# The three layers with heads 64 wide get an attention of their own, and the last of them a feed-forward that works on turned values

## What was changed

`wide_attention` takes the place of `attention` in L2a, L2x and L2f. It goes in steps n of eight heads, two units k = 0, 1. Where `by_pe` is set (L2a and L2f), TensorE puts the mask into the scores' bank with a product by the identity ahead of the scores, and VectorE makes both subtractions out of PSUM; in L2x VectorE adds the mask, and GpSimd makes the subtraction of k = 0. VectorE sums the exponentials, GpSimd multiplies the weights by the reciprocal ahead of their transposes, and the products with the values come out turned, the two units in the two halves of one bank's partitions, so that nothing is turned back. The bias of L2a is added to x by GpSimd. In L2f the result stays turned, and `paired_experts` takes the place of `gated_ffn`: the gates are turned in `expert_values`, stored in DRAM and read from there spread over 64 partitions each, VectorE multiplies, and TensorE makes the products with nothing to turn. The weights are laid out to match.

```diff
+def wide_attention(nc, layer, x, w, consts, heads, zT=None, kvT=None, scale=1.0, qscale=1.0, shared=False, mask=None,
+                   by_pe=False, values=None, valuesT=None):
...
+    J = heads // 8
+    RING, TURNED = 6, 4
+    END = NB * J
+    own_norm = zT is None
+    kv_each = 1 if shared else J
...
+        S = [m.ps(f"S{i}") for i in range(2)]
+        T = [m.ps(f"T{i}") for i in range(2)]
+        O = [m.ps(f"O{i}") for i in range(2)]
+        GA, GB = m.ps("GA"), m.ps("GB")
...
+        def _(pe):
+            def scores(n):
+                b, j = divmod(n, J)
+                pe.wait_ge(q_ready, n + 1)
+                pe.wait_ge(k_ready, b + 1 if shared else n + 1)
+                if by_pe:
+                    for k in range(2):
+                        wait(pe, less_ready[k], n)
+                        nc.tensor.matmul(S[k][:, :], consts["identb"][:, :], consts["causal"][:, :], start=True, stop=False)
+                else:
+                    wait(pe, added_ready, 2 * n)
+                for g in range(4):
+                    for k in range(2):
+                        rows = slice(64 * k, 64 * k + 64)
+                        last = nc.tensor.matmul(S[k][:, part(g)], qT[rows, b % 2, 4 * j + g, :],
+                                                kT[rows, b % 2, 0 if shared else 4 * j + g, :],
+                                                start=not by_pe, stop=not by_pe or g == 3)
+                        if g == 3:
+                            last.then_inc(s_full, 1)
+            def turn(n):
+                for k in range(2):
+                    u = 2 * n + k
+                    pe.wait_ge(weight_ready, u + 1)
+                    wait(pe, prT_ready, u - 1)
+                    for g in range(4):
+                        last = nc.tensor.transpose(T[k][:, part(g)], pr[:, u % RING, g, :], consts["ident"][:, :])
+                    last.then_inc(t_full, 1)
+            def values_of(n):
+                b, j = divmod(n, J)
+                pe.wait_ge(prT_ready, 2 * n + 2)
+                wait(pe, oT_ready, n - 1)
+                if values is None:
+                    pe.wait_ge(v_ready, b + 1 if shared else n + 1)
+                out = O[n % 2]
+                if shared:
+                    for k in range(2):
+                        last = nc.tensor.matmul(out[64 * k:64 * k + 64, :], v[:, b % 3, :],
+                                                prT[:, (2 * n + k) % TURNED, :, :].rearrange("p g j -> p (g j)"),
+                                                start=True, stop=True)
+                else:
+                    for g in range(4):
+                        for k in range(2):
+                            cols = slice(64 * (8 * j + 4 * k + g), 64 * (8 * j + 4 * k + g) + 64)
+                            mine = values[:, b, cols] if values is not None else v[:, b % 3, cols]
+                            last = nc.tensor.matmul(out[64 * k:64 * k + 64, part(g)], mine,
+                                                    prT[:, (2 * n + k) % TURNED, g, :], start=True, stop=True)
+                last.then_inc(o_full, 1)
...
+            for n in steps:
+                b, j = divmod(n, J)
+                if inside(n):
+                    scores(n)
+                ys = summed(n) + (j > 0) if valuesT is None else 0
+                normed_until = b + 2 if own_norm else 0
+                keyed = b + 1 if shared else (b + 1) * J + j
+                if seq(b + 1):
+                    query(b + 1, j)
+                if inside(n - 2):
+                    turn(n - 2)
+                if seq(b + 1) and kv_at(j):
+                    key(b + 1, j, ys, normed_until)
+                if valuesT is None and j == 0 and seq(ys):
+                    project(ys, keyed + 1, normed_until)
+                if own_norm and j == J - 1 and seq(b + 2):
+                    norm(b + 2, keyed + 1, ys)
+                if values is None and seq(b + 1) and kv_at(j):
+                    value(b + 1, j)
+                if inside(n - 2):
+                    values_of(n - 2)
...
+            for n in steps:
+                b, j = divmod(n, J)
+                if inside(n - 3):
+                    take_out(n - 3)
+                if inside(n - 1):
+                    softened(n - 1, 0)
+                if seq(b + 1):
+                    take_query(b + 1, j)
+                if inside(n - 1):
+                    softened(n - 1, 1)
+                if inside(n - 2):
+                    take_turned(n - 2, 0)
+                    take_turned(n - 2, 1)
+                if seq(b + 1) and kv_at(j):
+                    take_key(b + 1, j)
+                if own_norm and j == J - 1 and seq(b + 2):
+                    take_norm(b + 2)
+                if values is None and seq(b + 1) and kv_at(j):
+                    take_value(b + 1, j)
...
+            def greatest(n, k):
+                u = 2 * n + k
+                b = n // J
+                dve.wait_ge(s_full, u + 1)
+                wait(dve, t_full, u - RING + 1)
+                scored = S[k][:, :].rearrange("p (g j) -> p g j", j=P)
+                if not by_pe:
+                    if mask is None:
+                        term = consts["causal"][:, :].rearrange("p (g j) -> p g j", j=P)
+                    else:
+                        dve.wait_ge(mask_landed[b % 2], 16 * (b // 2 + 1))
+                        term = smask[:, b % 2, :].unsqueeze(1).to_broadcast([P, 4, P])
+                    nc.vector.tensor_tensor(pr[:, u % RING, :, :], scored, term, ALU.add).then_inc(added_ready, 1)
+                    dve.wait_ge(added_ready, u + 1)
+                    scored = pr[:, u % RING, :, :]
+                wait(dve, less_ready[k], n - 1)
+                nc.vector.tensor_reduce(mx[:, u % 4, :], scored, AX.X, ALU.max).then_inc(mx_ready, 1)
+            def lessened(n, k):
+                u = 2 * n + k
+                dve.wait_ge(mx_ready, u + 1)
+                scored = S[k][:, :].rearrange("p (g j) -> p g j", j=P) if by_pe else pr[:, u % RING, :, :]
+                nc.vector.tensor_tensor(pr[:, u % RING, :, :], scored,
+                                        mx[:, u % 4, :].unsqueeze(2).to_broadcast([P, 4, P]),
+                                        ALU.subtract).then_inc(less_ready[k], 1)
+            def totalled(n, k):
+                u = 2 * n + k
+                dve.wait_ge(exp_ready, u + 1)
+                wait(dve, weight_ready, u - 3)
+                nc.vector.tensor_reduce(rz[:, u % 4, :], pr[:, u % RING, :, :], AX.X, ALU.add).then_inc(sum_ready, 1)
+                dve.wait_ge(sum_ready, u + 1)
+                nc.vector.reciprocal(rz[:, u % 4, :], rz[:, u % 4, :]).then_inc(rz_ready, 1)
...
+            for n in steps:
+                b, j = divmod(n, J)
+                if own_norm and j == J - 1 and seq(b + 2):
+                    if J == 1 or b + 2 == 0:
+                        statistics(b + 2)
+                    normalised(b + 2)
+                if inside(n - 1):
+                    totalled(n - 1, 0)
+                if inside(n):
+                    greatest(n, 0)
+                    if by_pe:
+                        lessened(n, 0)
+                if inside(n - 1):
+                    totalled(n - 1, 1)
+                if inside(n):
+                    greatest(n, 1)
+                    lessened(n, 1)
+                if valuesT is None and j == 0 and seq(summed(n)):
+                    added(summed(n))
...
+            def weighed(n, k):
+                u = 2 * n + k
+                pool.wait_ge(rz_ready, u + 1)
+                nc.gpsimd.tensor_tensor(pr[:, u % RING, :, :], pr[:, u % RING, :, :],
+                                        rz[:, u % 4, :].unsqueeze(2).to_broadcast([P, 4, P]),
+                                        ALU.mult).then_inc(weight_ready, 1)
...
+def expert_values(nc, layer, aT, values, w, combine, heads, consts, scratch):
...
+        @block.sync
+        def _(sp):
+            sp.wait_ge(turned_ready, 4)
+            sp.dma_start(scratch, turnedw[:, :]).then_inc(stored, 16)
+            sp.wait_ge(stored, 16)
+        @block.scalar
+        def _(act):
+            for i in range(4):
+                act.wait_ge(turned_full, i + 1)
+                nc.scalar.copy(turnedw[:, i * 512:(i + 1) * 512], turned[i][0:heads * E, :]).then_inc(turned_ready, 1)
         @block.tensor
         def _(pe):
+            for i in range(4):
+                for j in range(4):
+                    last = nc.tensor.transpose(turned[i][0:heads * E, j * P:(j + 1) * P], combine[:, 4 * i + j, :],
+                                               consts["ident"][:, :])
+                last.then_inc(turned_full, 1)
...
+def paired_experts(nc, layer, x, valuesT, w, scratch):
+    E, GB = 8, 4
+    GROUPS = NB // GB
+    CH = 4 * E
+    N = GROUPS * CH
+    RING, TILES = 4, 4
...
+        m = Names(nc, ctx, layer)
+        share = m.sb("share", [P, TILES, 2, 512])
```

(97 more changed lines are left out.)

186 lines of the change are left out of this document (added).

## The program it belongs to

```python
# L2_attn: 16 heads of 64, causal, layernorm ahead
logits = einsum('nhid,nhjd->nhij', q, k) * scale + causal
out = einsum('nhij,nhjd->nhid', softmax(logits), v).reshape(N, S, 1024) @ Wo + bo
# L2_xattn: 16 heads of 64, one k and one v shared by all heads, additive mask
sim = einsum('bhid,bjd->bhij', q, k) + mask[:, None, :, :]
out = einsum('bhij,bjd->bhid', softmax(sim), v).reshape(b, n, 1024) @ Wout
# L2_ffn: 8 heads of 64, 8 experts a head, gm = one_hot(argmax(gates)) * gates
values = einsum('bhne,ehdk,bnd->bhnk', gm, value_experts, x)
out = einsum('bhij,bhjk->bhik', softmax(causal(q * SCALE @ k)), values)
out = einsum('bhne,ehkd,bhnk->bhnd', gm, output_experts, out).sum(axis=1)
```

## Baseline

| stage | tiles | window in the trace, us | what it has |
|---|---|---|---|
| causal attention, 16 heads | L2a | 1507 to 1785 | 64 units |
| attention with shared k and v, 16 heads | L2x | 1840 to 2055 | 64 units |
| values of the experts | L2f_values | 2138 to 2289 | VectorE busy 141 of 151 us |
| causal attention, 8 heads | L2f | 2288 to 2396 | 32 units |
| output experts | L2f_out | 2396 to 2564 | 512 transposes, 512 products of 128 x 128 |
| whole kernel | | span 3333.6 | this execution 3335.42 us |

### Its profile

The page is one execution under the profiler, slowest core; times in us unless marked ns, Lnnn a source line. Parts: engine busy times, 40 slices in busy tenths (PEclk is TensorE's granted clock), DMA queues, the critical chain, the costliest instruction groups (busy, mean ns, idle before and its releaser), DMA issues. The chain is left out here.

```text
span 3333.6 us, 65582 instructions
## 1 busy us (share of the span) xinstructions
PE 2926.9 (88%) x23532; PEld 2149.4 (64%) x23532; DVE 2141.1 (64%) x5356; ACT 1257.8 (38%) x2530; POOL 824.0 (25%) x1184
## 2 busy tenths in 40 slices
PE   7588497979998899999994899798998889699998
PEld 5366365547877556668884898436998557455555
DVE  2277464249995556656664775598754556588885
ACT  3133132415553322224552454102443124455554
POOL 1176553100004200000001100274100544333341
PEclk9899698989999999999997899799998579799999
DMA  1100000000001043331001000000000000000000
GB/s 45 50 2 2 28 2 2 0 4 1 0 0 81 28 109 97 96 100 34 0 0 70 7 6 2 9 0 1 0 0 4 0 36 3 1 1 1 1 1 14
DMA packets 27118, 70.16 MB, mean 21 GB/s; under 512 B 3328, under 2 KB 7952, under 8 KB 25360
## 3 DMA queue, kind: packets, MB, share of 16 engines
q1 hardware_dynamic: 26896, 67.17, 6.2%
HBM read 65.57 MB, written 1.59 MB: 20 GB/s over the span
## 5 line engine op out<-in xcount | busy, mean ns | idle before, releaser
L2576 POOL TENSOR_TENSOR L3f_spots<-L3f_spots,L3f_value 128x256 bf16<-128x256 bf16 x256 | 168.6, 694 | 261.1 <-DVE L3f_spots L2734 261.1
L2688 ACT ACTIVATE L3f_expd<-L3f_A,L3f_offset 128x512 f32<-128x512 f32 x256 | 161.9, 684 | 136.1 <-PE L3f_A L2596 136.1
L2752 DVE SCALAR_TENSOR_TENSOR L3f_gated<-L3f_B,L3f_expd 128x1024 f32<-128x1024 f32 x128 | 156.7, 1224 | 67.2 <-ACT L3f_expd L2688 57.9
L1619 PEld LDWEIGHTS L1f_y<-weights,L1f_h 128*128 128x128 f32 x1056 | 138.2, 193 | 63.0 <-issue 56.9
L1746 DVE TENSOR_TENSOR L1f_h<-L1f_gate,L1f_up_ps 128x512 f32<-128x512 f32 x132 | 90.8, 688 | 134.6 <-ACT L1f_gate L1651 115.5
L1651 ACT ACTIVATE L1f_gate<-L1f_gate_ps 128x512 f32<-128x512 f32 x132 | 78.8, 597 | 242.8 <-PE L1f_gate_ps L1605 242.6
L2596 PE MATMUL L3f_A<-weights,L3f_simsT 64*128 64x512 f32 x512 | 145.8, 644 | 6.3 <-ACT L3f_expd L2688 6.1
L2222 PE MATMUL L2f_values_up<-weights,L2f_values_src 128*128 128x512 f32 x256 | 128.0, 627 | 19.2 <-POOL L2f_values_src L2192 9.9
L2616 PE MATMUL L3f_W<-ident,L3f_gated 128*128 128x128 f32 x1024 | 141.6, 282 | 1.2 <-DVE L3f_gated L2752 1.2
L1619 PE MATMUL L1f_y<-weights,L1f_h 128*128 128x128 f32 x1056 | 138.8, 277 | 4.2 <-DVE L1f_h L1757 4.2
L1605 PE MATMUL L1f_gate_ps<-zT,weights 128*128 128x512 f32 x264 | 137.4, 603 | 0.0
(11 more groups left out here) (678 smaller groups left out, 7549.1 us busy)
## 6 DMA issues: line engine op xcount, KB each, us to landing
L1f_share<-shares SPq DMA_DIRECT2D x128, 256.0 KB, 3.5
weights<-in_w_L_ffn SPq DMA_DIRECT2D x1, 6432.0 KB, 18.1
weights<-in_w_L_ffn SPq DMA_DIRECT2D x1, 4644.0 KB, 13.8
weights<-in_w_L_ffn SPq DMA_DIRECT2D x1, 2837.0 KB, 10.0
weights<-in_w_L_attn SPq DMA_DIRECT2D x1, 2244.5 KB, 7.8
weights<-in_w_L_attn SPq DMA_DIRECT2D x1, 2112.0 KB, 7.9
weights<-in_w_L_ffn SPq DMA_DIRECT2D x1, 1996.0 KB, 7.7
weights<-in_w_L_xattn SPq DMA_DIRECT2D x1, 1890.0 KB, 7.5
```

What stands on the lines that cost most here:

```text
L1619: last = nc.tensor.matmul(Y[g % 2][:, part(j)], h[:, (n - LAG) % RING, part(j)], w["down"][:, part(c)], start=(c == 0 and j == 0), stop=(c ...
L2576: nc.gpsimd.tensor_tensor(spots[:, g, :, :], spots[:, g, :, :], value[:, g, :].unsqueeze(1).to_broadcast([P, nk, K]), ALU.mult).then_inc(s ...
L2688: nc.scalar.activation(expd[:, p % 2, i, :], A[:, i, :], ACT.Exp, bias=offset[:, b % 2, h:h + 1]).then_inc(exp_ready, 1)
L2752: v.scalar_tensor_tensor(gated[:, p % 2, :, :], B[:, :, :], K + 0.5, expd[:, p % 2, :, :], ALU.is_gt, ALU.mult).then_inc(gated_ready, 1)
```

## Timing with the edit

Run time went up by 0.51%.

The changed kernel takes 3349.36 us (median of 5 runs, 3346.81 to 3352.97); the kernel before took 3335.29 us beside it. The ratio is 1.0051 with a 95% interval of 1.0041 to 1.0062: the change makes the kernel slower by half a per cent, 14 us. The profiled execution's span is 3346.7 us, against 3333.6.

What follows compares the result with a forecast made beforehand. The prediction took TensorE to bound three of the four stages, with VectorE becoming the limit in L2x. Its sum was 3334 - 33 - 20 + 2 - 43 + 3 = 3243 us, range 3205 to 3290 us.

Steps and rivals of the forecast that it cites:

- 43 us less were forecast: Output experts (L2f_out): TensorE needs 113 instead of 168 us, reads 105 us; with interference 125 us, 43 us less.
- the rate of the 33.5 MB of reads: Output experts: 128 transfers of 256 KB at 320 GB/s when full, scaled from 23.4 MB in 240 us at 30.5%: 105 us.
- The rival named in the prediction: Output experts: spread reads don't overlap better than in L1f, 2.6 us each; stage 333 us, whole 3451 us; chance of slower 0.06.
- 33 us less were forecast: Causal layer with 16 heads (L2a): 1.0 us saved in each of 32 steps, 33 us less.
- the saving a step: L2a, of about 8.4 us a step: transposes 0.47, bias products 0.1, halves 0.9 saved, mask 0.45 added; together 1.0 us.
- The two halves of columns: L2a: the eight products with the values (16 records, 1.9 us) go to two column halves, saving 0.9 us a step.
- the two mask products: L2a: TensorE's added products for the mask cost 0.45 us a step, an estimate.
- 20 us less were forecast: Layer with shared k and v (L2x): 195 instead of 215 us with waits, 20 us less.
- VectorE becomes the limit: L2x: TensorE falls to about 5.1 us a step; VectorE stays near 160 us and sets the limit.
- 2 us more were forecast: Causal layer with 8 heads (L2f): 110 instead of 108 us, 2 us more.
- The size of the loop through the scores' bank: L2f: bank comes free only after VectorE's last subtraction; a loop of about 6.2 us for 16 steps.
- The 3 us for the gates' transposes: Ahead of the values of the output experts: turning the gates adds 3 us.

## Looking back

### Why the prediction was wrong

The prediction was 3243 us, 91 us less; measured were 3349 us, 14 us more.

**The main cause.** TensorE's work shrank, as forecast, and the time came back as waits. In the windows of the four stages TensorE's busy time fell from 685.7 to 592.4 us, by 93 us, while its idle time rose from 8.3 to 121.6 us. Where TensorE had stood alone at the limit, the change hands the limit to the reads from DRAM and to ScalarE's order of copies, and each of the stages is as long as before or longer. Each of the two largest waits that a run shortened is worth more than the loss: with the reads of the output experts taken from another place in DRAM, the same bytes and count, the kernel took 3315.5 us (34 less), and with one product moved in TensorE's order 3326.9 us (22 less). Both together would leave about 3293 us by adding the two (an estimate, no run has both), still 50 us above the forecast: what remains are savings that were taken too large.

**The output experts: 43 us less were forecast, the stage grew by 4.** That TensorE needs less there was right in kind: 132 us busy instead of 170 (113 were forecast). The step that failed is the rate of the 33.5 MB of reads that bring the gates. The prediction took 97 GB/s at 30.5% of the engines in an earlier layer, scaled it to 320 GB/s at 100%, 105 us, and allowed 125 us. The engines were full at 192 GB/s, the reads took 171 us, and VectorE waited 88 us for gates. A share of busy time at low demand does not say what the same reads give when they overlap: the same form of read, put in place of these, reached 195 GB/s. Where the reads come from makes most of it: from another buffer, with no bytes shared between partitions and 4 KB in one piece, the products spanned 137 us instead of 175, at 238 GB/s (with other numbers in place of the gates). Whether the sharing, the addresses or the length of a piece does it stays open. Sharing rows in pieces of 2 KB isn't enough, since about half of each group's reads ran at 235 GB/s with it and the rest at 170. Why these two levels, and what sets the 238 GB/s, was not found; pieces of 4 KB from shared rows or of 2 KB from unshared ones, and more reads in flight than the ring of four tiles allows, were not tried. The rival named in the prediction, reads that do not overlap and cost 2.6 us each, was right about the place; the price was 1.3 us each (128 in 171 us).

**The causal layer with 16 heads: 33 us less were forecast, its scores spanned 5 us more.** Two steps failed. First, a wait was left out: k, the projection and the norm share one PSUM bank, ScalarE copied k out of it behind two copies of turned weights (1.06 us), and TensorE stood for 0.89 us in each step with the product for v ready behind it. With only that product moved ahead, the scores spanned 227.8 us instead of 250.1 (245.2 before the change). Second, the saving a step was too large: 1.0 us was forecast, 7.91 - 7.35 = 0.56 us is what is left when the wait is gone. The two halves of columns do run side by side, as forecast: the 16 records of the products with the values take 1.02 us from their first start to the next load, the mask's (before, 8 records took 0.83 to 0.94 us to the next start). That saves 0.7 to 0.8 us instead of the 0.9 forecast, and the two mask products take 0.54 us from that load to the scores instead of the 0.45 added; what makes up the rest of the missing saving wasn't followed. The cost of a step had been taken as 8.4 us, from a window with the stage's ends in it; from score to score it was about 7.9 us.

**The layer with shared k and v: 20 us less were forecast, its scores spanned 8 us more.** That VectorE would be near 160 us was right (155 us busy), and so was TensorE's work (161 us, 5.2 a step). The step that failed is that VectorE becomes the limit: it too waited, in 199 us. Part of the time hung on the order of ScalarE's work (101 us busy): copying k ahead of the turned weights alone brought the scores from 199.5 to 188.6 us, 11 us less. That is still only 3 us under the 191.4 before, and what sets it then was not found. In the changed kernel TensorE also waited 18 us for turned weights in a stretch of 180 us; that the query's copy and the exponential ahead of them cause this is read from the order and was not tried.

**The causal layer with 8 heads: 2 us more were forecast, and 1.6 us more were measured** (scores span 90.0 us instead of 88.4). The size of the loop through the scores' bank was right: 6.0 us a step, forecast 6.2, and TensorE did wait for VectorE's last subtraction there, 5.2 us in all. But that this loop alone sets the step isn't shown: TensorE waited another 5.2 us for the copies of turned weights, and when these were put behind the copy of k the scores spanned 105 us, so they lie on the path too. And the next stage starts later, with VectorE waiting 10.8 us for its first read: 17.6 us from the last score to the first product of the output experts, 12.3 before. This was not in the sum. The 3 us for the gates' transposes can't be seen: the stretch that has them, from the last score of the layer with shared k and v to the first of this one, took 247.7 us instead of 253.7.

### What to carry to other kernels

When work is taken from the engine that sets the time, write down for every bank and buffer who empties it, and in which place of that engine's order: a product that could run is lost behind one that waits. A transfer rate at low demand is no forecast of the rate at full demand; put the bytes that the change adds over the time that the change leaves, and look for a stretch of the trace that already runs at that rate with the same addresses. Reads of the same size and count can run at different rates by where their bytes lie, so the source of a read belongs in the forecast too.

### What the runs showed of the hardware

128 reads of 256 KB, each of two rows of 2 KB that 64 partitions share, ran at 170 GB/s in about half of each group and at 235 GB/s in the rest, with the 16 transfer engines 97.4% busy on the whole. The same bytes and count from another buffer, 4 KB in one piece and nothing shared, ran at 238 GB/s (97.9% busy). So a full busy share went with three rates. Filling 128 partitions a read lifted the upper level to 275 GB/s and left the lower one, in two of its four stretches with the engines busy only 60 to 80% of the time. A read with a dimension of 2 outermost ran on 13.1% of the engines, at 49 GB/s. In that run TensorE's granted clock averaged 0.59 in the stage (between its levels of 1.2 and 2.4 GHz, 0.50 and 1.00), in which it was busy 231 of 660 us; with 132 of 175 us busy it was 0.98.
